# Folding the last attention's query weights into its keys, and one pipeline for the last attention and the sign projection

## The edit

The stages `last_cross_projections`, `last_cross_attention` and `sign_projection` go; `experts` and the new `last_stages` take their work over.

- `experts` is written anew and unrolled over all 8 batches, with an order of steps per engine (`EXPERTS_ORDER`). It also makes K' with its bias (8 products `key`), then G = Wq' K' (8 products `g`) and bq K' (2 products `bias`, on 128 equal columns), each split by ACT and DVE into the `big` buffer, where the next stages find them. It splits four matrices itself (the last attention's key and query matrices, and the next stage's two). Gates are worked out for pairs side by side in one instruction where that goes.
- Rows are turned by DMA instead of PE (`TurnedRows`): ACT writes hi, POOL lo, into one of two row buffers, and one DMA transpose brings both into `hT`.
- `self_attention` (second layer) loses the `late` load and the load in its middle; its background splitting takes one 128x256 piece per batch; its buffers are smaller.
- `last_stages` is one pipeline over 8 batches, unrolled, up to 7 batches in flight: norm, DMA turn, scores = 12 matmuls of 128x128 against G and two against the bias row, max, exp, turn of the probabilities on PE, product with the context, addition to `x`, norm, DMA turn, sign product, addition, store. The context comes in two DMAs of 1 MB.

```diff
-W_BASE, W_AG, W_L1Q, W_L1KV, W_L1O, W_LXQ, W_LXK, W_SIGN = range(...)
+W_BASE, W_AG, W_LXK, W_LXQ, W_L1Q, W_L1KV, W_L1O, W_SIGN = range(...)
...
+class TurnedRows:
+    def scale(self, dve, b):
+        i = b % 2
+        dve.wait_ge(self.rooted, b + 1)
+        after(dve, self.lo_ready, b - 1)
...
+    def hi(self, act, b):
+        i = b % 2
+        act.wait_ge(self.z_ready, b + 1)
+        after(act, self.turned[i], 16 * (b // 2))
+        self.chip.nc.scalar.activation(self.zhl[i][:, 0:D], self.z[i], ACT.Copy).then_inc(self.hi_ready, 1)
+    def lo(self, pool, b):
...
+    def turn(self, sp, b):
+        i = b % 2
+        sp.wait_ge(self.lo_ready, b + 1)
+        out = self.chip.hT[:, b * 2 * D:(b + 1) * 2 * D].rearrange("p (c t) -> p c t", t=P)
+        sp.dma_start(out, self.zhl[i], transpose=True).then_inc(self.turned[i], 16)
...
+EXPERTS_ORDER = {
+    "tensor": """
+        key_0 key_1 key_2 base_0 base_1 gates_0 key_3 gates_1 key_4 share_turn_0 key_5 key_6 key_7 share_turn_1 up_0
+        up_1 g_0 g_1 g_2 g_3 g_4 g_5 gates_2 gates_3 base_2 up_2 share_turn_2 base_3 base_4 up_3 up_4 share_turn_3
+        base_5 up_5 base_6 up_6 base_7 up_7 g_6 g_7 bias_0 bias_1
+    """,
...
+LAST_ORDER = {
+    "tensor": "+++++scores_0 ++++pv_0 +sign_0 +++++prob_turn_0",
+    "vector": "++++++first_stats_0 ++++max_0 ++second_z_0 ++++++first_z_0 +++x_add_0 +++second_stats_0 ++++prob_lo_0 out_0",
+    "scalar": "++++first_hi_0 second_hi_0 ++prob_hi_0 +++++ctx_hi_0 +++exp_0",
+    "gpsimd": "+++++first_lo_0 +second_lo_0 ++second_root_0 ++++++first_root_0 ++++ctx_lo_0",
+    "sync": "++++++first_turn_0 ++second_turn_0 store_0",
+}
...
+                    if what == "scores":
+                        first.wait_turned(pe, b)
+                        after(pe, exped, b - 1)
+                        out, at = S[b % 2][:, 0:P], slice(b * P, (b + 1) * P)
+                        product(nc, out, tokens(chip, b),
+                                lambda half, n: g[half][:, n * WIDE + b * P:n * WIDE + (b + 1) * P], CH, stop=False)
+                        nc.tensor.matmul(out, ident, r[0][:, at], start=False, stop=False)
+                        nc.tensor.matmul(out, ident, r[1][:, at], start=False, stop=True).then_inc(scored, 1)
...
-        experts(chip, 2, 3, 0, [W_L1O, W_LXQ])
-        self_attention(chip, 1, {"q": 0, "k": 1, "v": 1, "o": 4}, 2, [W_SIGN], late=W_LXK)
-        last_cross_projections(chip, 3, 2, 5)
-        last_cross_attention(chip)
-        sign_projection(chip, 5)
+        experts(chip, 2, 3, 4, 5, 0, [W_L1O, W_SIGN])
+        self_attention(chip, 1, {"q": 0, "k": 1, "v": 1, "o": 4}, 2, [])
+        last_stages(chip, 2)
...
-    weights[W_LXQ] = matrix(a["L1_xattn_Wq"].T)
+    weights[W_LXQ] = matrix(a["L1_xattn_Wq"])
```

More of the change, by code:

```diff
@@ L708, in step @@
                         background.split_lo(pool, b)
-                    if what == "k_lo" and late is not None and isinstance(b, int) and b == 0:
+                    if what == "k_lo" and not first and isinstance(b, int) and b == 0:
                         pool.wait_ge(o_weight_hi, 1)
@@ L1479, in experts @@
+def experts(chip, base_slot, ag_slot, k_slot, q_slot, coming, prefetch):
     nc, io = chip.nc, chip.io
     n_ag = NE * RANK + NE + 1
[L1481 to L1486, removed]
@@ L1492, in experts @@
+    lay = carve(chip.small, [(2 * n_ag, F32), (2 * P, F32), (2 * P, F16), (2 * P, F16), (2 * NE, F32), (2 * NE, F32),
+                             (2 * NE, F32), (2, F32), (4, F32), (2, F32), (2, F32), (2, F32)] * 2)
+    names = ("hg", "hw", "hi", "lo", "e", "w", "w2", "top", "den", "sum", "fixed", "inv")
+    bufs = [dict(zip(names, lay[len(names) * i:len(names) * (i + 1)], strict=True)) for i in range(2)]
+    CHAIN = 9
     with chip.begin():
         sem = chip.sem
-        G = Ring("G", chip.psum[0:2], sem)
@@ L1495, in experts @@
[L1495 to L1501, removed]
@@ new lines, in experts, with wide, wide_at @@
+        y_done, x_bias, x_added = sem("y_done"), sem("x_bias"), sem("x_added")
+        wide_done, wide_hi, wide_lo = sem("wide_done"), sem("wide_hi"), sem("wide_lo")
+        staged = list(chip.n_staged)
+        background = Splitting(chip, sem, coming, [n + 16 for n in staged], 4)
+        def wide(what, n):
+            return {"key": 0, "g": NB, "bias": 2 * NB}[what] + n
+        def wide_at(what, n):
+            if what == "bias":
+                return r, slice(n * D, (n + 1) * D)
+            return (k if what == "key" else g), slice(n * D, (n + 1) * D)
@@ L1935, in sign_projection, with schedule, two, deep @@
+        def schedule(name, step):
+            for it in range(-far, NB):
+                for what, _, ahead in order[name]:
+                    if 0 <= it + ahead < NB:
+                        step(what, it + ahead)
+        def two(x, b, width=P):
+            return x[:, (b % 2) * width:(b % 2 + 1) * width]
+        def deep(x, b):
+            return x[:, (b % DEEP) * D:(b % DEEP + 1) * D]
         with nc.Block() as block:
@@ L1953, in _, with step @@
+                schedule("gpsimd", step)
             @block.tensor
             def _(pe):
-                norm.turn(pe, 0)
-                for b in range(NB):
-                    if b + 1 < NB:
-                        norm.turn(pe, b + 1)
-                    t_, a = norm.place(b)[0], A.use(b)
-                    pe.wait_ge(t_.free, t_.done)
-                    pe.wait_ge(a.free, a.n)
-                    product(nc, a.tile[:], tokens(chip, b), columns(chip.weight(slot)), CH).then_inc(a.full, 1)
+                def step(what, b):
+                    if what == "scores":
[6 more added lines that the diff above has]
+                        nc.tensor.matmul(out, ident, r[1][:, at], start=False, stop=True).then_inc(scored, 1)
+                    if what == "prob_turn":
+                        pe.wait_ge(exped, b + 1)
+                        after(pe, p_lo, b - 1)
+                        turn(chip, T[b % 2], two(prob, b), 1).then_inc(p_turned, 1)
+                    if what == "pv":
+                        pe.wait_ge(p_lo, b + 1)
+                        pe.wait_ge(ctx_lo, b + 1)
+                        after(pe, x_added, b - 1)
+                        product(nc, Y[b % 2][:], lambda half, _: two((ph, pl)[half], b),
+                                lambda half, _: deep(c[half], b), 1).then_inc(attended, 1)
+                    if what == "sign":
+                        second.wait_turned(pe, b)
+                        after(pe, added, b - 1)
+                        product(nc, A[b % 2][:], tokens(chip, b), columns(chip.weight(sign_slot)), CH).then_inc(signed, 1)
@@ L1964, in _ @@
+                schedule("tensor", step)
             @block.scalar
@@ L1972, in _, with step @@
                 nc.scalar.activation(t[:, 2:3], t[:, 1:2], ACT.Ln, bias=1.0).then_inc(steps, 1)
-                for b in range(NB):
-                    norm.split_hi(act, b)
+                def step(what, b):
+                    if what == "ctx_hi":
+                        act.wait_ge(ctx_in[b * 2 // NB], 16)
+                        after(act, attended, b + 1 - DEEP)
+                        nc.scalar.activation(deep(ch, b), cst[:, b * D:(b + 1) * D], ACT.Copy).then_inc(ctx_hi, 1)
+                    if what == "first_hi":
+                        first.hi(act, b)
+                    if what == "second_hi":
+                        second.hi(act, b)
+                    if what == "exp":
+                        act.wait_ge(scaled, b + 1)
+                        after(act, p_turned, b - 1)
+                        nc.scalar.activation(two(prob, b), S[b % 2][:, 0:P], ACT.Exp, bias=two(nm, b, 1), scale=scale,
+                                             accum_out=two(rs, b, 1)).then_inc(exped, 1)
+                    if what == "prob_hi":
+                        act.wait_ge(p_turned, b + 1)
+                        after(act, attended, b - 1)
+                        nc.scalar.activation(two(ph, b), T[b % 2][:, 0:P], ACT.Copy).then_inc(p_hi, 1)
```

828 lines of the change are left out of this document (423 added, 405 removed).

## The computation

```
experts:         x += z Wb' + b + 2 * sum_e w_e (z A_e') B_e'      w: softmax gates less a threshold, kept where >= 0, renormed
last attention:  Q = z Wq' + bq ; K = c Wk' + bk ; x += softmax(Q K' / sqrt(512)) c
sign projection: x += softplus(scale) * (z S)                       z = layernorm(x) each time
```

## Where the time went without the edit

| | us |
|---|---|
| median of 3 runs | 1142.21 (1139.73 to 1144.22) |
| the profiled execution | 1145.58, its span 1143.8 |
| experts | 775.9 to 858.1 |
| second self attention | 859.1 to 1023.3 |
| last projections, last attention, sign projection | 1024.3 to 1143.8 |

### Its profile

One profiled execution on the slowest core, in us unless ns is written; L12 is line 12 of the kernel. 1 busy time (PEld: TensorE's weight loads), 2 busy tenths in 40 slices (PEclk: granted clock), 3 DMA queues, 4 the chain that ended last, 5 costly groups with the idle time before them and its releaser, 6 DMA issues. The chain is left out here.

```text
span 1143.8 us, 22333 instructions
## 1 busy us (share of the span) xinstructions
PE 957.1 (84%) x6462; PEld 491.4 (43%) x6560; DVE 837.7 (73%) x2129; ACT 635.9 (56%) x1766; POOL 651.2 (57%) x631
## 2 busy tenths in 40 slices
PE   2489996789966999999999999976757888768868
PEld 1134453434423555555555555533433555434434
DVE  6589996358846999999999999956764656645255
ACT  3278886524335767676666766641225778723331
POOL 3678897446656777766767666621434667530220
PEclk9989998789989999999999999998877789789889
DMA  8289999643354565655556565540115878930111
GB/s 344 82 127 153 166 167 187 109 145 71 73 129 74 120 131 118 131 111 122 126 113 134 110 128 121 121 111 19 37 38 109 144 132 150 177 65 1 38 37 74
DMA packets 358754, 129.90 MB, mean 114 GB/s; under 512 B 344480, under 2 KB 345120, under 8 KB 356256
## 3 DMA queue, kind: packets, MB, share of 16 engines
q1 hardware_dynamic: 358688, 129.10, 54.0%
HBM read 42.01 MB, written 2.10 MB: 39 GB/s over the span
## 5 line engine op out<-in xcount | busy, mean ns | idle before, releaser
L156 PE MATMUL bank<-w_hi,hT 128*128 128x512 f16 (+2 forms) x1024 | 334.6, 383 | 34.0 <-PEq L348 12.5
L156 PE MATMUL bank<-w_lo,hT 128*128 128x512 bf16 (+2 forms) x472 | 178.8, 379 | 0.0
L156 PE MATMUL bank<-w_hi,small 128*128 128x512 f16 x512 | 162.8, 379 | 9.7 <-DVE small L1462 8.7
L156 PEld LDWEIGHTS bank<-w_hi,hT 128*128 128x128 f16 (+1 forms) x1024 | 104.4, 103 | 141.3 <-issue 37.2
L836 ACT ACTIVATE big<-bank,small 128x128 f32<-128x128 f32 x512 | 143.7, 382 | 27.3 <-DVE small L926 24.8
L702 POOL TENSOR_TENSOR big<-big 128x512 f16<-128x512 f32 x104 | 125.3, 1217 | 27.9 <-ACT big L847 17.4
L1296 POOL TENSOR_TENSOR small<-small,mhalf 128x4 f32<-128x4 f32 x64 | 64.5, 1008 | 128.9 <-DVE small L967 128.9
L926 DVE TENSOR_REDUCE small<-bank 128x4 f32<-128x512 f32 x128 | 86.8, 687 | 58.9 <-PE bank L751 58.4
L156 PE MATMUL bank<-small,big 128*128 128x17 f16 (+2 forms) x1728 | 107.9, 195 | 15.4 <-DMA big<-big 11.0
L1393 ACT ACTIVATE small<-small 128x128 f32<-128x128 f32 x256 | 98.7, 390 | 0.0
L156 PEld LDWEIGHTS bank<-small,big 128*128 128x128 f16 (+1 forms) x1728 | 70.5, 98 | 65.7 <-issue 14.8
(11 more groups left out here) (173 smaller groups left out, 2006.1 us busy)
## 6 DMA issues: line engine op xcount, KB each, us to landing
stage<-in_weights SPq DMA_DIRECT2D x16, 1024.0 KB, 5.3
stage<-in_weights SPq DMA_DIRECT2D x64, 256.0 KB, 2.8
big<-big SPq DMA_TRANSPOSE x176, 3.3
x<-in_x SPq DMA_DIRECT2D x2, 1024.0 KB, 5.9
big<-in_ctxT SPq DMA_DIRECT2D x1, 2048.0 KB, 16.7
big<-in_ctx SPq DMA_DIRECT2D x8, 256.0 KB, 2.9
out<-big SPq DMA_DIRECT2D x8, 256.0 KB, 2.0
big<-in_vectors SPq DMA_DIRECT2D x5, 256.0 KB, 11.7
```

What stands on the lines that cost most here:

```text
L156: last = nc.tensor.matmul(out, lhs(a, c), rhs(b, c), start=start and n == 0, stop=stop and n == 3 * chunks - 1)
```

## On the chip

The edit saved 2.9% of the run time.

The changed kernel takes 1108.71 us (median of 4 runs, 1104.48 to 1112.88) against 1140.97 for the kernel before: ratio 0.9713, 95% interval 0.9673 to 0.9754. Run again later it took 1109.8 us, ratio 0.9732 (0.9706 to 0.9758). The forecast was 1102, its range 1087 to 1121. The profiled execution, the longest of the four, took 1112.88 us, with a span of 1111.1.

The account below looks back on a forecast made before the run. No engine was full in the last five stages: each is a chain that fills and empties alone, so overlap can be won. Terms 10 - 4 - 46.5 = -40.5 on 1145.6 gave 1105, stated as 1102 for the median; range 1087 to 1121.

Parts of the forecast that it names:

- the 10 forecast: Experts' stage: longer by 10 us, from 82.3 to 92, as PE takes on more products; bounds 86 and 107.
- their 73: Last stages: 73 us instead of 119.5, in one pipeline; bounds 66 and 91.
- its sign for the waiting order: Experts' stage: PE waits for DVE summing to over 15 us would show the rival of waits at every gate and eviction.
- the wait at the gate chain: Experts' stage: PE waits once for the second gate chain on DVE, 2.4 us long, losing about 2 us.
- the rival at 107 us, 1117: Experts' order waits at every gate and eviction: stage 107 us instead of 92, whole 1117; chance 0.16.
- Second self attention (-4): Second self attention: shorter by 4 us because two loads of 1 MB leave it; bounds 0 and 9.
- the part turn: Last stages: from the first maximum DVE makes one partial turn of the loop, 1 us, before seven full ones.
- The 6.3 put on top for clock, waits and table: Last stages, added to 66.4 us: 4 for PE's clock in the fill, 1 for DVE waits, 1.3 for a table load.
- the second table load: Last stages: exp may need another ACT table load after Ln's, 0 to 1.3 us, taken as 1.3.
- the turn's place behind the second MB: Last stages' fill: the first DMA turn stands behind the context's second MB on the same queue, 0 to 5.3 us, taken as 2.
- that DVE sets the pace: Last stages: DVE has the most work per batch, 5.7 us, against 4.8 for POOL and 4.8 for PE at full clock.
- The rival that they stay on the path: Last stages: both DMA turns exposed in each loop turn, 12.2 us a batch, stage 129 us, whole 1157; chance 0.02.

Follow-up runs that it names:

- Experiment 1: The changed kernel with GpSimd's additions of the base bias and last three weight splits moved behind the second chain of shares: 1097.15 us.
- experiment 2: The changed kernel with GpSimd's order kept, DVE evicting key_3 and key_4 before the share chains, PE making key_5 and key_6 before the first share turn: 1107.17 us.
- experiment 7: The kernel before, with the two weight loads in its second self attention cut from 1 MB to 64 columns each: 1139.32 us.
- Experiment 6: The changed kernel with ScalarE splitting the first row before the context's first batch, and softplus right before the first exponential: 1106.35 us.
- experiment 8: The changed kernel with the scaling of the last stages' rows done by ScalarE, DVE making only the shift: 1109.08 us.
- experiment 5: The changed kernel with each batch's first norm, statistics to turn, one turn of the loop later in the last stages: 1128.24 us.

## Review

### Why the prediction came out as it did

The whole came 6.7 us above the forecast. That it lies so near is in part two misses of opposite sign: the experts' stage 8.4 us over the 10 forecast, the last stages 3.0 under their 73. Of the prediction's signs the experts' 88 to 98 us failed; its sign for the waiting order (over 15 us of PE waiting for DVE) did not appear either, with 8.4.

**Experts (+10 forecast, +18.4 measured): the step that failed is the wait at the gate chain.** By the sum's terms: start 5.1, measured 5.9; PE's products with the cold loss 81.3, measured 84.7; waits 3, measured 8.6; tail 1.4, measured 1.4. The prediction read the chain as 2.4 us (its rows give 2.5), from a moment when POOL was idle, and put POOL's additions and splits beside it at no price. "DVE and POOL have each some 60 us of work by the same rows, below PE's 79" counted each engine alone; DVE came to 70.5. Experiment 1 takes most of the contention off the first two chains and gives the forecast's sum back: 91.6 us, for 91 worked out and 92 taken. The cold start, for which the prediction had no row, cost 2.4 us in the first product (4.96 for 2.59; the granted clock was 0.60 there). The 0.8 us more at the start fit the same contention the other way round: POOL's second root, 0.56 us alone, began behind a split on DVE and took 1.55, and the key matrix's lo half stands behind it:

```profile
775.38 1.22 DVE L1806 TENSOR_TENSOR w_lo<-stage,w_hi 128x1024 bf16<-128x1024 f32 x1
```

```profile
775.54 1.55 POOL L1508 TENSOR_TENSOR big<-big,mhalf 128x1 f32<-128x1 f32 x1 [0.45 <-DVE big L1502]
```

That the order alone lost the time (the rival at 107 us, 1117) is not what happened: PE had one long wait and not one at every gate, and experiment 2 gained nothing. The sign stood in the trace of before: the scaling of the earlier trace rows, 586 ns in the mean, spread from 534 to 1606 ns.

**Second self attention (-4): a wrong reading, and a size that isn't shown.** The 20.0 us batch of the earlier trace rows was not the one with the load, which was issued before the addition at 985.26 in a batch of 15.6 us; in that batch of 20.0, here from the end of one addition to the end of the next, the granted clock was 0.57:

```profile
985.94:1005.96 20.02, 14.85 (x179) 9.27 (x182) 10.29 (x20) 14.90 (x47) 10.93 (x12) 0.57 0.89 154
```

The changed kernel, with no load there, has such a batch too, 20.03 us at 0.66, and the next one 15.43 at 1.00:

```profile
967.82:987.85 20.03, 19.03 (x174) 10.16 (x172) 10.88 (x23) 13.65 (x45) 11.14 (x14) 0.66 0.68 124
987.85:1003.28 15.43, 11.77 (x174) 7.79 (x172) 11.05 (x23) 12.85 (x42) 10.68 (x14) 1.00 0.87 161
```

The stage took 156.8 to 165.3 us in the eleven traces here with the changed attention, 160.2 in the mean, and 164.2 in the one trace of before, an execution 4.6 us longer than its kernel's median. By the traces that is about 4 us less. The medians leave less: the whole fell by 32.3 us, and 18.5 more in the experts' stage with 49.5 less in the last stages make 31.0 of it, so the self attention and all that comes ahead of the experts gained 1.3 us; in the second series (1140.2 to 1109.8) they lost 0.6. So 4 is neither shown nor ruled out; the loads' own part is 0.2 to 5.0 (experiment 7). The profiled execution, at 165.0, happened to show none of it.

**Last stages (73, measured 70.0): near in sum, in part by luck.** From the stage's start to the first maximum 13.5 us for 16; the part turn from there to the first addition of a context product 5.3 for 1; the three turns before any output 16.2 for 15; the four behind them 19.9 for 19.4; from the last addition to the end 15.1 for 15. The 6.3 put on top for clock, waits and table have no stretch of their own: what they cover is the part turn, mis-sized by 4.3, which ran at a granted clock of 0.50. Two of the sum's terms cost nothing: the second table load (below), and the turn's place behind the second MB, taken as 2, since ACT's split of the context let the turn go out only 8.7 us into the stage, when it took 3.1. Experiment 6 shows the 2.6 us that appear when it goes out at 4.2.

In the part turn and the three turns DVE is close to full, as the prediction has it, with PE at a clock of 0.58:

```profile
1054.64:1076.83 22.19, 15.36 (x79) 8.22 (x80) 19.91 (x51) 9.37 (x26) 15.21 (x18) 0.58 0.41 77
```

These turns took 5.4 us, where 5 were counted, because two scalings took 1.83 to 1.88 us together for 1.08: the same contention, beside POOL's lo parts. It made 842 ns of 586 in the mean, 4.1 us in all:

```profile
L1516 DVE TENSOR_SCALAR big<-x,big 128x512 f32<-128x512 f32 x16 | 13.5, 842 | 7.4 <-POOL big L1508 7.1
```

The next turn took 7.2 us, with PE busy throughout, and the last three 3.7 to 4.9. So that DVE sets the pace holds for the first turns only, and taking 9.8 us off DVE gained nothing in the sum (experiment 8).

**Turns by DMA.** The rival that they stay on the path is wrong for this order; with a step less of distance a part of the path comes to light (experiment 5), 19.8 us of the 56 that the rival had (129 for 73). The Trainium skill (VectorE: DVE Perf Modes, "The three transpose paths") compares the duration of one transpose on TensorE and by DMA. Here the rows' 3.1 us from issue to use were covered; the comparison itself was not run, since no transposes by PE were put in their place.

**The second table load.** Both loads are there, as taken, but the second cost nothing of the 1.3 us put down for it: it was hidden behind ACT's wait for the first maximum, which came at 1054.64:

```profile
1044.18 1.28 ACT L2026 ACT_TABLE_LOAD   x1
...
1052.07 1.28 ACT L2040 ACT_TABLE_LOAD   x1
```

The Trainium skill (ScalarE: Activation LUTs, "Table sets: the hidden batching unit") has `ln` and then `exp` in one load; this kernel as built loads twice.

### What to carry to other kernels

The busy times of VectorE and GpSimd can't be added side by side: beside GpSimd instructions that read SBUF, a short VectorE step on two SBUF operands cost up to a whole GpSimd instruction here, so a chain of small steps on the path wants GpSimd idle or only writing, and GpSimd's long work moved to where VectorE's steps read PSUM (L1826 was not stretched). Read the spread of a line's durations, and not only its mean, before using it in a stage that sets other engines beside it. Turns by DMA cost nothing here at the distance that the order gives them, and a step less cost 19.8 us with the rest of the row's path; the first one of a stage is better issued ahead of most of the bulk loads than behind them.

### What the hardware showed that was not expected

A `TENSOR_TENSOR` of 16 elements a partition on DVE took 0.18 us alone, 0.87 to 1.19 when it met one of POOL's additions (1.1 to 1.2 us each), and 0.18 beside POOL's fills. A DMA turn of 128x1024 took 3.1 us from issue to the first product that uses it, and 5.7 with two loads of 1 MB ahead of it on the queue. The second self attention, the same code in eleven traces, took between 156.8 and 165.3 us, more than most edits tried here moved the time.
